# At the change of batches SyncE requests each row block's residual rows one turn by DMA later

## The chip, the cores and the metric

One core of a Trainium2 chip runs the kernel. Its engines are TensorE (PE), VectorE (DVE), ScalarE (ACT), GpSimd (POOL) and SyncE (SP), which here issues all DMAs. The metric is the device time of one execution in microseconds. Three runs of the kernel before took 2098.49, 2105.12 and 2109.47 us; the median is 2105.12.

## The reference

Two layers work on `x`, 2 batches of 512 rows by 1024. Each layer has a cross attention on a context of 1024 rows per batch and a feed-forward part, each with a layer norm ahead and the residual added behind:

```python
x = x + L0_xattn(layernorm(x), ctx, ...)   # fake-quantised product with ctx
x = x + L0_ffn(layernorm(x), ...)          # base product, LoRA weighted by a router
x = x + L1_xattn(layernorm(x), ctx, ctx, mask, wq, wk, wv, wo, 0)
x = x + L1_ffn(layernorm(x), ...)          # base product, LoRA of the best expert
```

The change lies in the third line. There 32 query heads of 128 columns attend over 8 key and value heads, with rotary positions and a softmax in float32:

```python
raw = einsum('bhqd,bhkd->bhqk', q, k) / sqrt(128)
attn = softmax(raw + mask)
out = einsum('bhqk,bhkd->bhqd', attn, v)   # then out @ wo, added to x
```

## The kernel before

The first stage, up to some 550 us, makes keys and values of both batches, the first attention and the first feed-forward part. The last stage, after the heads, is the second feed-forward part. Float32 operands are split into a high and a low part, and each product is three matmuls (`mm3`, lines 43 to 45).

Between them runs one loop over passes p = 0 to 65, written out by hand for each engine with the same four turns w = 0 to 3 per pass. Heads 0 to 31 belong to batch 0 and 32 to 63 to batch 1. The pass p does at once: the scores and softmax of head p (four row blocks of 128 queries, number n = 4p + w), the values of head p - 1, the query projection of head p + 2, and the output projection of a finished pair of heads. All engines wait for each other through semaphores; each runs its own list in order.

**The turn.** The softmax of block n ends with `p_lo` on VectorE (line 1499), which writes the low part of the probabilities into `pp`. SyncE then issues `turn_p(n)` (line 617), a DMA that transposes them into `pT`. The value product of a head on TensorE (`pT` by `vsb`) needs all four turns of that head. In pass p SyncE's turn w issues `turn_p(4p + w + 1)`, so the last turn that head 33 needs, number 135, is issued in (33, 2). `pp` has three buffers.

**The weight blocks.** At the start of a pass SyncE loads four weight blocks of 256 KB (`load_w`, line 593: two of `wq`, two of `wo`). ScalarE splits off the high part (line 1766), one block per turn, and GpSimd the low part. ScalarE's list in a turn is: `p_hi`, the split, the exponential of a later block.

**The residual rows.** `xa` (named `x_lo` in the trace) holds four row blocks of 128 by 1024 of the batch at work. In every pass VectorE adds half of an output projection to each block (`wo_add`, line 1150 of the trace, the helper `tt`), once per turn. Pass 33 adds the last half of batch 0. Then the blocks go to the scratch `x3_d` (line 728) and the rows of batch 1 come from the scratch `x2_d` into the same buffers (line 731), each transfer 512 KB. Pass 34 is the first that adds to the new rows, and in it VectorE waits for each block's load (`d_xa`). The old load may overwrite the buffer only when the store has landed, so SyncE waits for the store's semaphore `d_xs[w]` first. In pass 65 the same store lines run for batch 1, without loads.

**SyncE's list in pass 33**, in order: four weight loads; then for each w the turn `4*33 + w + 1`, a wait for VectorE's addition to block w, the store, the wait for the store, the load. Pass 34 starts with four weight loads again.

Four passes earlier, in pass 29, SyncE issues in each turn a 1 MB load of `hTa`, `hTb` or `hTc` (`load_h`, line 597) behind that turn's `turn_p`, without waiting for a landing.

Of the kernel before, what the change touches and what calls it, by code (L numbers as in the profile page):

```python
# [114 lines left out]
def build_in(nc, ctx, A, out):  # L115
# [3 lines left out]
    def signal(name, order, step=1):  # L119
        return Signal(nc, ctx, name, list(order), step)  # L120
# [6 lines left out]
    x2_d = nc.dram_tensor("x2_scratch", [8, 128, 1024], F32, kind="Internal").ap()  # L127
# [52 lines left out]
    xa = x_lo  # L180
# [135 lines left out]
    def has_wo(q):  # L316
        return 2 <= q < 66
# [147 lines left out]
    d_xa = [signal(f"d_xa{i}", [1], 16) for i in range(4)]  # L465
    d_xs = [signal(f"d_xs{i}", range(2), 16) for i in range(4)]
# [27 lines left out]
    def sync_program(e):  # L494
# [6 lines left out]
        def load(name, dst):  # L501
            e.dma_start(dst, A[name]).then_inc(d_const[name].sem, 16)
# [86 lines left out]
        def load_w(key):  # L589
            n = W_AT[key]  # L590
            if W_BEFORE[n] is not None:
                e.wait_ge(p_wlo.sem, p_wlo[W_BEFORE[n]])
            e.dma_start(araw[:, W_SLOT[n], :], w_src(key)).then_inc(d_ar[W_SLOT[n]].sem, 16)

        def load_h(b, w):
            e.wait_ge(d_khl[w // 2].sem, d_khl[w // 2]["h", 4 * b + 3])
            e.dma_start(f32(hT_part(w)), h_d[b, :, :, w // 2, :, w % 2 * 256:w % 2 * 256 + 256].rearrange(
                "p i l (k t) -> p i l k t", k=2)).then_inc(d_h[w].sem, 16)

        def load_k(G):  # L600
            if G < 16:
                if G > 1:
                    e.wait_ge(t_s.sem, t_s[16 * (G - 2) + 15])
                e.dma_start(f32(ksb[:, G % 2, :, :]), k_d[G]).then_inc(d_k[G % 2].sem, 16)

        def load_v(G):
            if G < 16:
                if G > 0:
                    e.wait_ge(t_av.sem, t_av[4 * (G - 1) + 3])
                e.dma_start_transpose(vsb[:, :, :], v_d[G].rearrange("p a b -> p (a b)")).then_inc(d_v.sem, 16)  # L610

        def turn_p(n):
            H, i = n // 4, n % 4
            e.wait_ge(v_pl.sem, v_pl[n])
            if H > 1:
                e.wait_ge(t_av.sem, t_av[H - 2])
            e.dma_start_transpose(turned(H)[:, :, i * 128:i * 128 + 128], pp[:, n % 3, :]).then_inc(d_pt[i].sem, 16)  # L617

        def load_mask(b, i):
            e.dma_start(mask[:, i, :], A["mask"][b * 4 + i]).then_inc(d_m[i].sem, 16)  # L620

        def load_x3(i):
            e.wait_ge(d_xs[i % 4].sem, d_xs[i % 4][i // 4])
            if i >= 3:
                e.wait_ge(v_y.sem, v_y[i - 3, 1])
            e.dma_start(x3[:, i % 3, :], x3_d[i]).then_inc(d_x3[i % 3].sem, 16)

        def load_up(k):
            if k > 2:
                up_done(e, UP_BEFORE[k])  # L630
            elif k == 0:

                e.wait_ge(p_wlo.sem, p_wlo[W_AT["o", 62, 1]])
            elif k == 1:
                e.wait_ge(p_qlo.sem, p_qlo.last)
            else:
                e.wait_ge(v_qr.sem, v_qr.last)
            e.dma_start(raw3(k), A["up"][k]).then_inc(d_r3[UP_SLOT[k]].sem, 16)
# [51 lines left out]
        for p in range(66):  # L690
            if p % 4 == 0:
                load_k(p // 4 + 1)
            if 0 < p and 2 * p + 6 < 128:
                load_w(("q", 2 * p + 6))
            if has_wo(p + 1) and p < 62:
                load_w(("o", p + 1, 0))
                load_w(("o", p + 1, 1))
            if 0 < p and 2 * p + 7 < 128:
                load_w(("q", 2 * p + 7))
            for w in range(4):  # L700
                if (p, w) == (63, 0):
                    e.wait_ge(v_max.sem, v_max[255])
                    load_x3(0)
                if (p, w) == (0, 3):
                    for o in range(2):
                        e.wait_ge(d_khl[o].sem, d_khl[o].last)
                if 4 * p + w + 1 < 256:
                    turn_p(4 * p + w + 1)
                if 61 <= p <= 63 and w == 2:
                    load_w(("o", p + 2, 0))  # L710
                    load_w(("o", p + 2, 1))
                if w == 0 and 1 <= p <= 64 and (p - 1) % 4 == 3:
                    load_v((p - 1) // 4 + 1)
                if p == 29:
                    e.wait_ge(t_q.sem, t_q[31, w])
                    load_h(1, w)
                if (p, w) in UP_LOAD_AT:
                    load_up(UP_LOAD_AT[p, w])
                for i in ([w + 2] if w < 2 and p == 31 else [w - 2] if w >= 2 and p == 30 else []):
                    e.wait_ge(v_max.sem, v_max[124 + i])  # L720
                    load_mask(1, i)
                if p == 63 and w == 2:
                    load_x3(1)
                    load_x3(2)
                if has_wo(p) and p % 32 == 1 and p > 1:
                    b = p // 32 - 1
                    e.wait_ge(v_xa.sem, v_xa[p, w])
                    e.dma_start(x3_d[4 * b + w], xa[:, w, :]).then_inc(d_xs[w].sem, 16)
                    if b == 0:
                        e.wait_ge(d_xs[w].sem, d_xs[w][0])  # L730
                        e.dma_start(xa[:, w, :], x2_d[4 + w]).then_inc(d_xa[w].sem, 16)
            if p == 62:
                e.wait_ge(t_q.sem, t_q.last)
                load("ag", ag_raw[:, :])
            if p == 63:
                e.wait_ge(v_lbz.sem, v_lbz["lbr"])
                load("lb", lbr[0:96, :])
            if p == 64:
                e.wait_ge(t_av.sem, t_av.last)
                load("eb", eb[:, :])  # L740
# [1240 lines left out]

    block = ctx.enter_context(nc.Block())
    block.sync(sync_program)
    block.tensor(tensor_program)
    block.vector(vector_program)
# [69 lines left out]
```

## Time and profile before

| | |
|---|---|
| runs | 2098.49, 2105.12, 2109.47 us |
| profiled execution | 2111.45 us, span 2109.7 us, 25557 instructions |
| mean granted clock | 0.991 of full |
| PE, PEld (weight load), DVE, ACT, POOL | 2039.2, 1526.8, 1614.9, 985.5, 708.4 us busy |
| DMA | 341.11 MB, 67.3% of 16 engines' span in SyncE's queue |
| chain that ended last | PE 81%, DVE 10%, DMA 4%, issue 2% |

Busy times are for one profiled execution. Engines overlap, so the shares do not add up to 100. Where a row in brackets ends with `[5.18 <-DMA pT<-pp]`, the engine stood idle 5.18 us before that instruction until the named DMA had landed. `SPq` rows are the DMA issues of SyncE's queue; their duration is the time for which the issue held SyncE, not the time to landing. A matmul's modelled duration is longer than the step from one to the next, because they are pipelined; the starts tell the pace.

### The profile page before, as it was taken

The page shows a single profiled execution, that of the slowest core. Times are in us where ns is not written, and L with a number is a line of the kernel's source. Part 1 is how long each engine was busy: PE and PEld are TensorE (multiplying, and loading weights), DVE is VectorE, ACT ScalarE, POOL GpSimd, SP SyncE. Part 2 cuts the span into 40 slices and gives each one's busy share as a digit, 9 for nine tenths or more (in the row PEclk, how much of TensorE's full clock was granted, in tenths as well). Part 3 has the DMA queues.
Part 4 walks back from the last instruction along what each step waited for, and adds up shares of the span by engine and source line. Part 5 has one row for each costly group of instructions (what it writes and reads, how often), then busy time and mean ns, then how long its engine had stood idle before and what let it go on. Part 6 is the DMA issues. An engine that isn't in the chain of part 4 may idle for free.

```text
span 2109.7 us, 25557 instructions
## 1 busy us (share of the span) xinstructions
PE 2039.2 (97%) x9140; PEld 1526.8 (72%) x9144; DVE 1614.9 (77%) x2903; ACT 985.5 (47%) x1402; POOL 708.4 (34%) x481
## 2 busy tenths in 40 slices
PE   8999999999989999999999998999999999999899
PEld 6777786877757777777777776777777777776587
DVE  5987797666678787887878788788787887878544
ACT  3231322222265565555556555555565555556300
POOL 1332232421134434343443433334434343443300
PEclk9999999999999999999999999999999999999899
DMA  7442543320988787786877998878787786877611
GB/s 275 156 151 88 191 152 108 131 100 38 329 186 184 142 171 170 149 187 138 184 165 146 188 244 207 194 159 177 150 166 174 149 188 137 183 152 144 180 65 70
DMA packets 654942, 341.11 MB, mean 162 GB/s; under 512 B 574720, under 2 KB 591360, under 8 KB 652768
## 3 DMA queue, kind: packets, MB, share of 16 engines
q1 hardware_dynamic: 654816, 339.48, 67.3%
q8 instruction: 73, 1.20, 0.2%
q14 instruction: 53, 0.43, 0.1%
HBM read 152.76 MB, written 44.04 MB: 93 GB/s over the span
## 4 chain that ended last, share of the span: by engine, by line
PE 81%; DVE 10%; DMA 4%; issue 2%; ACT 1%; POOL 1%; SPq 1%; DVEq 0%; ACTq 0%
PE ps L43 26%; PE ps L45 26%; PE ps L44 26%; PE ps L808 1%; DVE t_sb L1150 1%; DVE pp L1499 1%; DMA pT<-pp 1%; DMA araw<-in_wq 1%; DVE psb L1482 1%; SPq L617 1%; DMA raw<-in_ctxT 1%; DVE raw L1182 1%; DVE vhl_sb L1224 1%; DVE u_sb L1150 1%; POOL u_sb L1918 1%
## 5 line engine op out<-in xcount | busy, mean ns | idle before, releaser
L1807 ACT ACTIVATE psb<-psb,st 128x1024 f32<-128x1024 f32 x256 | 295.2, 1153 | 225.8 <-DVE st L1485 225.8
L1499 DVE SCALAR_TENSOR_TENSOR pp<-psb,st,pp 128x1024 f16<-128x1024 f32 x256 | 391.3, 1529 | 4.8 <-ACT pp L1814 2.8
L1482 DVE CUSTOM_DVE_ANT_0 psb<-ps,mask 128x1024 f32<-128x1024 f32 x256 | 313.4, 1224 | 95.0 <-PE ps L45 88.3
L1814 ACT ACTIVATE pp<-psb,st 128x1024 f16<-128x1024 f32 x256 | 293.8, 1148 | 146.6 <-DVE st L1494 143.7
L1942 POOL TENSOR_TENSOR wol<-araw,woh 128x512 fp32r<-128x512 f32 x128 | 167.0, 1305 | 441.5 <-ACT woh L1766 441.5
L1942 POOL TENSOR_TENSOR wql<-araw,wqh 128x512 fp32r<-128x512 f32 x128 | 165.1, 1290 | 339.3 <-ACT wqh L1766 339.3
L1150 DVE TENSOR_TENSOR x_lo<-ps,x_lo 128x512 f32<-128x512 f32 x264 | 181.0, 687 | 51.6 <-PE ps L45 51.4
L43 PE MATMUL ps<-ksb,qsb 128*128 128x512 f32 x512 | 201.3, 393 | 9.8 <-DVE st L1482 7.1
L43 PE MATMUL ps<-woh,osb 128*128 128x512 f32 x512 | 202.5, 396 | 8.5 <-DVE x_lo L1150 4.1
L43 PE MATMUL ps<-pT,vsb 128*128 128x512 f16 x512 | 195.9, 383 | 9.7 <-DMA pT<-pp 9.5
L45 PE MATMUL ps<-woh,osb 128*128 128x512 f32 x512 | 200.4, 391 | 0.0
L44 PE MATMUL ps<-wol,osb 128*128 128x512 f32 x512 | 200.3, 391 | 0.0
L44 PE MATMUL ps<-ksb,qsb 128*128 128x512 f32 x512 | 200.2, 391 | 0.0
L45 PE MATMUL ps<-ksb,qsb 128*128 128x512 f32 x512 | 200.1, 391 | 0.0
L43 PE MATMUL ps<-slots,wl 128*128 128x512 f32 x448 | 178.5, 398 | 20.2 <-DVE slots L1150 9.6
L44 PE MATMUL ps<-pT,vsb 128*128 128x512 f16 x512 | 195.1, 381 | 0.0
L45 PE MATMUL ps<-pT,vsb 128*128 128x512 f16 x512 | 194.8, 381 | 0.0
L44 PE MATMUL ps<-slots,wh 128*128 128x512 f32 x448 | 176.0, 393 | 0.0
L45 PE MATMUL ps<-slots,wh 128*128 128x512 f32 x448 | 176.0, 393 | 0.0
L1946 POOL TENSOR_TENSOR ua<-ua,ta 128x512 f32<-128x512 f32 x64 | 127.5, 1993 | 81.3 <-DVE ta L1150 81.3
L1504 DVE SCALAR_TENSOR_TENSOR osb<-ps,vsc,osb 128x512 fp32r<-128x512 f32 x64 | 48.1, 751 | 102.2 <-ACT osb L1822 102.2
L1800 ACT CAST qsb<-ua 128x512 fp32r<-128x512 f32 x64 | 39.7, 620 | 184.2 <-POOL ua L1946 184.2
(251 smaller groups left out, 4126.2 us busy)
## 6 DMA issues: line engine op xcount, KB each, us to landing
araw<-in_wq SPq DMA_DIRECT2D x128, 256.0 KB, 4.8
araw<-in_wo SPq DMA_DIRECT2D x128, 256.0 KB, 4.4
k_scratch<-khl SPq DMA_DIRECT2D x32, 512.0 KB, 3.6
ksb<-k_scratch SPq DMA_DIRECT2D x16, 1024.0 KB, 6.2
raw<-in_wv SPq DMA_DIRECT2D x16, 512.0 KB, 4.6
raw<-in_ctxT SPq DMA_DIRECT2D x16, 512.0 KB, 4.3
raw<-in_wk SPq DMA_DIRECT2D x16, 512.0 KB, 5.5
raw<-in_ctx SPq DMA_DIRECT2D x16, 512.0 KB, 4.7
```

The source lines that it names most:

```text
L43: e.matmul(dst, ll, rh, start=start, stop=False)
L44: e.matmul(dst, lh, rl, start=False, stop=False)
L45: return e.matmul(dst, lh, rh, start=False, stop=stop)
L1150: return e.tensor_tensor(dst, a, b, op)
L1482: e.tensor_tensor_reduce(out=psb[:, n % 3, :], in0=pair(n % 2 * 2), in1=mask[:, i, :], scale=1.0, scalar=LOWEST, op0=ALU.add, op1=ALU.max, ...
L1499: e.scalar_tensor_tensor(out=pp[:, r, 1024:2048], in0=psb[:, r, :], scalar=st[:, n // 4 % 4, 16 + i:17 + i], in1=pp[:, r, 0:1024], op0=ALU ...
L1504: e.scalar_tensor_tensor(out=osb[:, H % 3, 1, :], in0=bank(4), scalar=vsc[:, H // 4:H // 4 + 1], in1=f32(osb[:, H % 3, 0, :]), op0=ALU.mul ...
L1800: e.copy(qsb[:, H % 2, 0, :], ua[:, :]).then_inc(a_qhi.sem, 1)
L1807: e.activation(P, P, ACT.Exp, bias=c[:, 4 + i:5 + i], accum_out=c[:, 8 + i:9 + i]).then_inc(a_exp.sem, 1)
L1814: e.activation(pp[:, r, 0:1024], psb[:, r, :], ACT.Copy, scale=st[:, n // 4 % 4, 16 + i:17 + i]).then_inc(a_ph.sem, 1)
L1942: e.tensor_tensor(w_dst(key, 1), araw[:, W_SLOT[n], :], f32(w_dst(key, 0)), ALU.subtract).then_inc(p_wlo.sem, 1)
L1946: e.tensor_tensor(ua[:, :], ua[:, :], ta[:, :], ALU.add).then_inc(p_qu.sem, 1)
```

## The change

The wait for the store and the load of the new rows leave the branch of the store. They stand behind it under a condition on the number n = 4p + w, and for n = 133 to 136 they serve block r = n - 133. So block r is loaded one turn later: blocks 0 to 2 in turns 1 to 3 of pass 33, behind `turn_p(134)` to `turn_p(136)` and behind the store of the following block, and block 3 in turn 0 of pass 34, behind that pass's four weight loads and `turn_p(137)`. Each load still waits for its own block's store. No other engine's list changes.

```diff
                     b = p // 32 - 1
                     e.wait_ge(v_xa.sem, v_xa[p, w])
                     e.dma_start(x3_d[4 * b + w], xa[:, w, :]).then_inc(d_xs[w].sem, 16)
-                    if b == 0:
-                        e.wait_ge(d_xs[w].sem, d_xs[w][0])
-                        e.dma_start(xa[:, w, :], x2_d[4 + w]).then_inc(d_xa[w].sem, 16)
+                if 4 * 33 < 4 * p + w < 4 * 34 + 1:
+
+                    r = 4 * p + w - 4 * 33 - 1
+                    e.wait_ge(d_xs[r].sem, d_xs[r][0])
+                    e.dma_start(xa[:, r, :], x2_d[4 + r]).then_inc(d_xa[r].sem, 16)
```

## Rows read from the trace of the kernel before

**Rows 1.** The page, part 1: engine, busy us (share of the span), instructions
```profile
PE 2039.2 (97%) x9140; PEld 1526.8 (72%) x9144; DVE 1614.9 (77%) x2903; ACT 985.5 (47%) x1402; POOL 708.4 (34%) x481
```

**Rows 2.** All waits: engine, line, releaser, us in total, times, longest us
```profile
PE ps L43 <- DMA pT<-pp: 9.5, 6, 5.2
```

**Rows 3.** Timeline of PE, first value matmul of four heads: start us, duration us
```profile
1290.57 0.39 PE L43 MATMUL ps<-pT,vsb 128*128 128x512 f16 x1
...
1317.46 0.59 PE L43 MATMUL ps<-pT,vsb 128*128 128x512 f16 x1 [5.18 <-DMA pT<-pp]
...
1340.81 0.38 PE L43 MATMUL ps<-pT,vsb 128*128 128x512 f16 x1 [0.29 <-DMA pT<-pp]
...
1362.33 0.39 PE L43 MATMUL ps<-pT,vsb 128*128 128x512 f16 x1
```

**Rows 4.** Windows (us, busy by engine, granted PEclk, DMA share, GB/s)
```profile
1311.00:1312.00 1.00, 1.00 (x6) 0.73 (x4) 0.96 (x4) 0.32 (x1) 0.00 (x0) 1.00 0.00 0
...
1317.46:1325.00 7.54, 7.54 (x29) 3.60 (x30) 0.09 (x1) 1.43 (x3) 1.99 (x2) 0.82 0.80 224
```

**Rows 5.** Timeline of SyncE's queue at the change: start us, us held
```profile
1300.79 0.33 SPq L728 DMA_DIRECT2D x_scratch<-x_lo  x1
...
1303.41 0.33 SPq L731 DMA_DIRECT2D x_lo<-x_scratch  x1
...
1303.83 4.41 SPq L617 DMA_TRANSPOSE pT<-pp  x1
...
1308.28 0.58 SPq L728 DMA_DIRECT2D x_scratch<-x_lo  x1
...
1311.56 0.32 SPq L731 DMA_DIRECT2D x_lo<-x_scratch  x1
...
1311.98 3.21 SPq L617 DMA_TRANSPOSE pT<-pp  x1
...
1325.52 0.43 SPq L593 DMA_DIRECT2D araw<-in_wq  x1
```

**Rows 6.** Timeline of VectorE in the same period
```profile
1300.68 1.28 DVE L1499 SCALAR_TENSOR_TENSOR pp<-psb,st,pp 128x1024 f16<-128x1024 f32 x1
...
1302.79 0.69 DVE L1150 TENSOR_TENSOR x_lo<-ps,x_lo 128x512 f32<-128x512 f32 x1 [0.57 <-PE ps L45]
...
1305.49 1.28 DVE L1499 SCALAR_TENSOR_TENSOR pp<-psb,st,pp 128x1024 f16<-128x1024 f32 x1
...
1309.57 1.82 DVE L1499 SCALAR_TENSOR_TENSOR pp<-psb,st,pp 128x1024 f16<-128x1024 f32 x1
...
1311.57 0.68 DVE L1150 TENSOR_TENSOR x_lo<-ps,x_lo 128x512 f32<-128x512 f32 x1
```

**Rows 7.** Timeline of SyncE's queue four periods earlier
```profile
1215.50 0.59 SPq L597 DMA_DIRECT2D hTa<-h_scratch  x1
...
1217.13 4.18 SPq L617 DMA_TRANSPOSE pT<-pp  x1
```

**Rows 8.** Landings of line 617 (turns), from its summary
```profile
DMA to landing us min/median/max: 4.2/4.4/9.5
```

**Rows 9.** Timeline of PE four periods earlier: first value matmuls
```profile
1200.91 0.39 PE L43 MATMUL ps<-pT,vsb 128*128 128x512 f16 x1
...
1223.64 0.38 PE L43 MATMUL ps<-pT,vsb 128*128 128x512 f16 x1 [1.03 <-DMA pT<-pp]
...
1245.80 0.38 PE L43 MATMUL ps<-pT,vsb 128*128 128x512 f16 x1 [0.45 <-DMA pT<-pp]
```

**Rows 10.** The chain of waits, in order of time: start us, us, what
```profile
1325.52 4.15 DMA araw<-in_wq
```

**Rows 11.** Timeline of ScalarE: the split of a head's first weight block, twice
```profile
1234.95 0.62 ACT L1766 CAST wqh<-araw 128x512 fp32r<-128x512 f32 x1 [4.13 <-DMA araw<-in_wq]
...
1329.69 0.62 ACT L1766 CAST wqh<-araw 128x512 fp32r<-128x512 f32 x1 [3.78 <-DMA araw<-in_wq]
```

**Rows 12.** Landings of line 593 (weight blocks), from its summary
```profile
DMA to landing us min/median/max: 2.6/4.6/9.9
```

## The prediction

> **What bounds the kernel now.** I read the page's busy shares first, then the waits of PE, then the timelines of PE and SyncE around the change, and last the chain of waits. PE is busy for 97% of the span [rows 1], so a change pays only where PE stands still. Among PE's waits the one for the turned probabilities (`pT<-pp`, the DMA of line 617) comes to 9.5 us in 6 waits, and the longest is 5.2 us [rows 2]. That one wait lies exactly at the change.
>
> PE starts the value product of one head per loop pass p. These starts measure the period. From 1340.81 to 1362.33 it is 21.52 us, with no wait in it. From 1290.57 (pass 33) to 1317.46 it is 26.89 us, and from 1317.46 to 1340.81 it is 23.35 us [rows 3]. Against three periods of 21.52 (64.56) the 71.76 us from 1290.57 to 1362.33 hold **7.20 us of loss**. It consists of the 5.18 us wait, the 0.29 us wait one period on, and a low clock after the first: PE had stood still, and in the 7.54 us from 1317.46 its granted clock is 0.82 on the mean, so part of them ran at 1.2 instead of 2.4 GHz [rows 4]: 0.18 x 7.54 = 1.36 us. The sum is 6.83; 0.37 us is small change that I don't assign.
>
> Why PE waits there: SyncE does everything in order. In pass 33 it stores row block w, waits until that store has landed, loads the new rows into the same buffer, and only then issues the next turn. The store issued at 1308.28 is followed by the load at 1311.56 and the turn (number 135, the last that head 33 needs) at 1311.98 [rows 5]. Yet VectorE had finished that turn's source at 1305.49 + 1.28 = 1306.77 [rows 6]. So the turn was 5.21 us late, and PE's wait is 5.18 us. While SyncE waited, the DMA engines had nothing to do: their share is 0.00 from 1311 to 1312 [rows 4], one of four such holes, one for each store.
>
> **The change part by part.** *Removed:* four waits of SyncE for a store just issued. *Added:* none; the same four waits stand one turn later. *Moved:* four 512 KB loads, each behind one more turn, the last one into pass 34 behind that pass's weight loads and turn 137. The number of DMAs and bytes stays.
>
> 1. Turn 134. Its source is ready at 1300.68 + 1.28 = 1301.96 [rows 6], the store of block 0 went out at 1300.79 [rows 5], so it now starts at 1301.96 instead of 1303.83. A turn behind one 512 KB transfer held SyncE 3.21 to 4.41 us [rows 5]; I take 3.21, because the store ahead is under way for 1.2 us already. SyncE is free at 1305.2.
> 2. Store of block 1 (0.58), whose rows are ready at 1302.79 + 0.69 = 1303.48 [rows 6], then the load of block 0 (0.33). That load's wait costs nothing: the first store had let its load go by 1303.41 even before [rows 5]. SyncE is free at about 1306.2.
> 3. Turn 135 starts at 1306.77, when its source is ready. Now 1 MB (a store and a load) is ahead of it. The nearest row is a turn behind one 1 MB load four periods earlier: 4.18 us on SyncE [rows 7]. From the end of SyncE's part to PE's start it took 1317.46 - (1311.98 + 3.21) = 2.27 us [rows 3, 5]. So PE can start at 1306.77 + 4.18 + 2.27 = 1313.2. PE is through with the work before it at 1317.46 - 5.18 = 1312.28. The wait falls from 5.18 to about 0.9. The bounds are 1306.77 + 3.21 + 2.27 = 1312.25 (no wait) and, by the longest landing of any turn, 1306.77 + 9.5 = 1316.3 (a wait of 4.0) [rows 8].
> 4. The clock. After waits of 1.03 and 0.45 us four periods earlier [rows 9] the period lost little more than the waits themselves, so I set the 1.36 us to zero. If the wait stays at 4 us, I put it back in full.
> 5. What is late next: the weight loads of pass 34, which queue behind turn 136, store 3 and load 2. Turn 136's source is ready at 1309.57 + 1.82 = 1311.39 [rows 6], SyncE is free at 1311.0 + 0.9 = 1311.9, the turn holds it 4.2, store and load 0.9: the first weight load goes out at 1317.0 instead of 1325.52 [rows 5]. It lands 4.15 us later [rows 10], at 1321.2. ScalarE wants it at 1329.69 - 3.78 = 1325.91 before [rows 11], which is 8.45 us after PE's value start, or 7.1 without the low clock; now 1313.2 + 7.1 = 1320.3. A wait of 0.9 us there, where 3.78 cost PE 0.29 and 4.13 cost it 0.45 [rows 3, 9, 11]: nothing is left for PE. With the longest landing of a weight load, 9.9 us [rows 12], it would wait 6.6 and PE perhaps 3.
> 6. The loads' own consumers. In pass 33 VectorE's addition to block 1 starts at 1302.79, 12.2 us after the value start, and the one to block 3 at 1311.57, 21.0 after [rows 3, 6]. Block 0 comes ahead of block 1, but its load goes out at about 1306, 7 us before pass 34's value start. Block 3's goes out behind four weight loads (about 2 us) and turn 137 (about 4), at about 1324, for a read at 1313.2 + 21.0 = 1334. Even if it took a turn's longest 9.5 us it would only just be there.
>
> The whole block can be checked against a stretch where SyncE already issues 1 MB loads between turns without waiting: four periods earlier two periods took 1245.80 - 1200.91 = 44.89 us [rows 9], 1.85 more than 43.04. There 2 MB stand ahead of the last turn; here 1.5 MB. I take half of 1.85, **0.9 us left**, which is also what steps 3 to 5 give. The gain is 7.20 - 0.9 = **6.3 us**. Against the profiled execution: 2111.45 (span 2109.7 and 1.75 around it) - 6.3 = 2105.2. That execution is 6.3 us over the median of the three runs, 2105.12; from the median I forecast **2098.8**. Behind the block every engine follows its own list in the same order, and PE's 97% leave nothing to take the gain up, so it arrives at the end.
>
> **The rivals.** *The ring is full anyway.* The row first: turn 134 held SyncE 4.41 us behind a single 512 KB load [rows 5], so a turn does stand behind what was issued ahead of it. The Trainium skill, "DMA: Bandwidth & Descriptors", section "Queues, rings and completion order", has it that each DMA engine consumes one issuer's descriptors in ring order. By that the deferred load would delay every turn as the wait did; the trace agrees with the order. Its price, from rows: turn 135 at a landing of, say, 8 us (between 6.45 in step 3 and 9.5) reaches PE at 1314.8, a wait of 2.5, and if the clock falls too, 1.36 more; with 0.5 for late weights 4.4 of the 7.2 remain. Gain 2.8, time 2102.3. For this rival speaks the share of 0.80 in the 7.54 us from 1317.46 [rows 4]. Against it speaks the share of 0.00 while SyncE waited [rows 4]: that is room for the moved loads. Chance 0.16.
>
> *Slower: three late landings in a row.* Turns and weight loads that all take their longest would undo the gain. If turn 135 takes 9.5 us [rows 8], it holds SyncE 9.5 - 2.27 = 7.2 us, to 1314.0; store and load 0.9; turn 136 another 7.2 and store and load 0.9, so the first weight load goes out at 1323.0 and lands 9.9 us later [rows 12], at 1332.9. Before it landed at 1325.52 + 4.15 = 1329.67 [rows 10], and from there ScalarE, VectorE, the next turn and PE's value start followed. They would follow 3.2 us later: time 2105.12 + 3.2 = 2108.3. It decides where that load lands after 1329.67, so three landings in a row must come near the worst of their lines. Chance 0.03.
>
> *The waits were not what held the turns.* Then the time stays, 2105.1. Against it stands the source ready 5.21 us before the issue. Chance 0.04.
>
> The forecast itself has 0.77: a gain of 5.0 to 7.2.
>
> **How the numbers follow.** The three runs of before lie from 2098.49 to 2109.47, some 5 us on either side of the median, and a median of a few runs can miss by 4. Gains of 2.8 to 7.2 reach from 2097.9 to 2102.3, and the rival without a gain to 2105.1; with that spread I give 2091 to 2106. About 0.5% (10.5 us) is what a measurement of this kernel can tell from no change. No case gains 10.5 us, so faster than that needs luck of 4 us in the medians: 0.16. Slower by 10.5 has no mechanism here, only spread: 0.02. Within 0.5%: 0.82.
>
> **What would show it.** In the changed kernel's trace turns 134 and 135 start at about 1302 and 1306.8 of this time axis, as soon as VectorE's rows allow; the longest of PE's waits for `pT<-pp` is under 2 us; the clock stays at 1.00 through the block; three periods from pass 33 take about 65.5 us instead of 71.76; SyncE no longer waits at the load of line 731; and VectorE's additions of pass 34 wait for no load. It is wrong if a turn in this block holds SyncE over 6 us, if ScalarE waits over 4 us for the first weight block, or if an addition waits for block 3.

## The result, and the profile after

The changed kernel takes 2098.87 us in the median of 20 runs, the kernel before 2106.04 in 20 runs beside it. The ratio is 0.9965 with a 95% interval from 0.9957 to 0.9973: faster by 7.4 us, between 5.7 and 9.1. A second comparison gave 0.9979 (0.9971 to 0.9988), a gain of 4.4 us, between 2.5 and 6.1. Both intervals hold 5.7 to 6.1 us.

The change itself can be read off without that spread: TensorE's value starts in passes 33 to 36, on the time axis of the profile after (start us, duration us; the answer to [rows 3]).

```profile
1290.88 0.39 PE L43 MATMUL ps<-pT,vsb 128*128 128x512 f16 x1
...
1313.46 0.38 PE L43 MATMUL ps<-pT,vsb 128*128 128x512 f16 x1 [0.89 <-DMA pT<-pp]
...
1335.01 0.39 PE L43 MATMUL ps<-pT,vsb 128*128 128x512 f16 x1
...
1356.55 0.39 PE L43 MATMUL ps<-pT,vsb 128*128 128x512 f16 x1
```

From 1290.88 to 1356.55 it is 65.67 us; before it was 71.76. The wait for the last turn of head 33 went from 5.18 to 0.89 us, the 0.29 us wait one pass on is gone, and so is the low clock, as the windows show (us, busy by engine, granted PEclk, DMA share, GB/s; compare [rows 4]):

```profile
1311.00:1312.00 1.00, 1.00 (x6) 0.81 (x6) 0.97 (x4) 0.25 (x3) 0.00 (x0) 1.00 1.11 251
...
1313.46:1321.00 7.54, 7.54 (x35) 4.34 (x36) 5.90 (x10) 3.76 (x6) 4.03 (x3) 1.00 1.05 287
```

The share can exceed 1 in a short window, because a packet counts with its whole time in the window in which it starts. The DMA engines, which stood at a share of 0.00 from 1311 to 1312, are now busy there, and in the 7.54 us behind the wait the granted clock is 1.00 instead of 0.82. From 1290 to 1335, in a window that ends at different points of the two kernels' work, the share of the DMA engines (the last but one column) rose from 0.87, in the kernel before,

```profile
1290.00:1335.00 45.00, 39.81 (x173) 27.96 (x172) 31.25 (x56) 22.63 (x32) 15.41 (x11) 0.96 0.87 210
```

to 1.00 in the kernel after:

```profile
1290.00:1335.00 45.00, 44.11 (x197) 32.10 (x195) 36.48 (x68) 25.95 (x37) 17.36 (x12) 1.00 1.00 234
```

SyncE's queue in pass 33 and at the start of pass 34 (compare [rows 5]; lines 728 and 733 are the store and the load):

```profile
1301.09 0.33 SPq L728 DMA_DIRECT2D x_scratch<-x_lo  x1
...
1302.29 1.96 SPq L617 DMA_TRANSPOSE pT<-pp  x1
...
1304.29 1.07 SPq L728 DMA_DIRECT2D x_scratch<-x_lo  x1
...
1305.41 0.44 SPq L733 DMA_DIRECT2D x_lo<-x_scratch  x1
...
1307.10 4.08 SPq L617 DMA_TRANSPOSE pT<-pp  x1
...
1317.18 0.43 SPq L733 DMA_DIRECT2D x_lo<-x_scratch  x1
...
1317.65 0.86 SPq L593 DMA_DIRECT2D araw<-in_wq  x1
...
1325.22 0.58 SPq L733 DMA_DIRECT2D x_lo<-x_scratch  x1
```

and VectorE's rows that it follows:

```profile
1303.09 0.69 DVE L1152 TENSOR_TENSOR x_lo<-ps,x_lo 128x512 f32<-128x512 f32 x1 [0.57 <-PE ps L45]
...
1305.79 1.28 DVE L1501 SCALAR_TENSOR_TENSOR pp<-psb,st,pp 128x1024 f16<-128x1024 f32 x1
```

The store of block 0 is followed by turn 134 at 1302.29. The store of block 1 and the load of block 0 follow without a pause. Turn 135 is issued at 1307.10, when its source is ready (1305.79 + 1.28 = 1307.07). In the kernel before it was 1311.98. SyncE's waits for a store, in the kernel before (line, releaser, us in total, times, longest),

```profile
SPq L731 <- DMA x_scratch<-x_lo: 9.9, 4, 2.7
```

have no row left in the profile after. The first weight load of pass 34 goes out at 1317.65 instead of 1325.52. What is late next is that load: ScalarE waits for it 2.82 us (before: 3.78, [rows 11]), and no wait of TensorE follows from it in the next pass.

```profile
1323.38 0.62 ACT L1768 CAST wqh<-araw 128x512 fp32r<-128x512 f32 x1 [2.82 <-DMA araw<-in_wq]
```

### The profile page after: what moved, and what is told of

Its sections match the earlier page's. It is cut to its first block, busy times and chain, and to the rows that moved or that the text cites. A ratio compares the mean times of both kernels' runs of the same rounds, so it can differ in the third digit from the quotient of the medians.

```text
span 2100.6 us, 25557 instructions
## 1 busy us (share of the span) xinstructions
PE 2034.8 (97%) x9140; PEld 1526.6 (73%) x9144; DVE 1634.0 (78%) x2903; ACT 987.5 (47%) x1402; POOL 689.8 (33%) x481
## 4 chain that ended last, share of the span: by engine, by line
PE 76%; DVE 14%; DMA 4%; issue 2%; ACT 1%; POOL 1%; SPq 1%; DVEq 0%; ACTq 0%
PE ps L43 24%; PE ps L45 24%; PE ps L44 24%; DVE t_sb L1152 2%; PE ps L810 1%; DVE raw L1184 1%; DMA pT<-pp 1%; DVE vhl_sb L1226 1%; DVE pp L1501 1%; DVE tmp L1181 1%; DVE u_sb L1152 1%; DVE tmp L1184 1%; DVE wl L1152 1%; DVE vsc L1210 1%; DVE psb L1484 1%
## 5 line engine op out<-in xcount | busy, mean ns | idle before, releaser
L1501 DVE SCALAR_TENSOR_TENSOR pp<-psb,st,pp 128x1024 f16<-128x1024 f32 x256 | 408.9, 1597 | 4.8 <-ACT pp L1816 2.8
L1948 POOL TENSOR_TENSOR ua<-ua,ta 128x512 f32<-128x512 f32 x64 | 105.4, 1647 | 82.3 <-DVE ta L1152 82.3
L43 PEld LDWEIGHTS ps<-woh,osb 128*128 128x128 f32 x512 | 96.5, 188 | 36.4 <-issue 13.0
L43 PEld LDWEIGHTS ps<-ksb,qsb 128*128 128x128 f32 x512 | 96.6, 189 | 31.6 <-DVE st L1484 6.1
```

The lines of the kernel that those rows point to most:

```text
L43: e.matmul(dst, ll, rh, start=start, stop=False)
L1501: e.scalar_tensor_tensor(out=pp[:, r, 1024:2048], in0=psb[:, r, :], scalar=st[:, n // 4 % 4, 16 + i:17 + i], in1=pp[:, r, 0:1024], op0=ALU ...
L1948: e.tensor_tensor(ua[:, :], ua[:, :], ta[:, :], ALU.add).then_inc(p_qu.sem, 1)
```

## The experiments

Each kernel was run five rounds beside the kernel before on the same chip. The measure for the mechanism is the time of the three periods from pass 33 in one profiled execution, next to the ratio with its interval. A period without any loss is 21.52 to 21.54 us, so three are 64.6. The last turn that head 33 needs is number 135, for head 34 it is number 139; the third column has TensorE's waits for these two.

Two profiles of the kernel before differ by 0.74 us in this measure, two of the changed kernel agree to 0.01. The intervals of the ratios are 3.4 to 5.9 us wide, so the ratios don't order kernels that lie 1 or 2 us apart; there the text goes by one trace each.

| kernel | three periods | waits for turns 135, 139 | ratio to before (95%) |
|---|---|---|---|
| before, first profile | 71.76 | 5.18, 0.29 | |
| before against itself | 71.02 | 3.89, 0.52 | 0.9999 (0.9991 to 1.0008) |
| changed kernel | 65.67 | 0.89, none | 0.9965 (0.9957 to 0.9973) |
| changed kernel again | 65.67 | 0.92, none | 0.9979 (0.9971 to 0.9988) |
| no wait, old order | 65.76 | 0.98, none | 0.9969 (0.9957 to 0.9981) |
| waits, no loads | 65.98 | 1.23, none | 0.9976 (0.9966 to 0.9985) |
| only blocks 0, 1 late | 70.88 | 0.99, 3.40 | 1.0 (0.9989 to 1.001) |
| only blocks 2, 3 late | 70.38 | 3.91, none | 0.9994 (0.9984 to 1.0003) |
| two turns late | 67.05 | none, 1.85 | 0.9977 (0.9967 to 0.9986) |
| three turns late | 68.29 | none, 1.80 | 0.999 (0.9981 to 0.9999) |
| spread | 66.18 | none, 1.01 | 0.9987 (0.9979 to 0.9996) |
| block 2 ahead of turn 137 | 66.97 | none, 1.83 | 0.9975 (0.9966 to 0.9984) |
| loads from GpSimd | 67.50 | 2.73, none | 0.9983 (0.997 to 0.9996) |
| halves | 65.03 | none, none | 0.9958 (0.9944 to 0.9972) |

### The kernel before again

> The kernel before against itself, for a second profile and for what the comparison gives when nothing differs. In its first profile PE waited 5.18 us and turn 134 held SyncE 4.41 us; the kernel in which only blocks 2 and 3 are late has the same list up to turn 135, and there it was 3.91 and 3.30. If the wait of the kernel before varies from execution to execution, its second profile lies at 3.5 to 5.2 us and three periods from pass 33 take 70.2 to 71.8 us. Ratio 1.000 within 0.001.

Its second profile (TensorE's first value matmuls, then the window behind the wait):

```profile
1311.46 0.38 PE L43 MATMUL ps<-pT,vsb 128*128 128x512 f16 x1 [3.89 <-DMA pT<-pp]
...
1335.37 0.38 PE L43 MATMUL ps<-pT,vsb 128*128 128x512 f16 x1 [0.52 <-DMA pT<-pp]
```

```profile
1311.46:1319.00 7.54, 7.54 (x27) 3.44 (x28) 1.14 (x3) 1.09 (x2) 3.30 (x2) 0.77 0.83 227
```

The wait of the kernel before is 3.89 us here and 5.18 in the first profile. Most of the 1.29 us between them is turn 134, which held SyncE 3.29 us instead of 4.41. The granted clock behind it fell as before, to 0.77 on the mean, so 0.23 x 7.54 = 1.7 us went there. The loss in three periods is 71.02 - 64.56 = 6.5 us, not 7.2. So what the changed kernel gains in the block is 71.02 - 65.67 = 5.4 us against this profile and 6.1 against the first. The changed kernel's own second profile repeats its 65.67 us; the ratio expected for it was 0.9955 to 0.9975, and 0.9979 came.

### The wait or the bytes

```diff
 # e1: pass 33, batch 0
-e.dma_start(x3_d[4 * b + w], xa[:, w, :])...
-e.wait_ge(d_xs[w].sem, d_xs[w][0])
+e.wait_ge(d_m[w].sem, d_m[w][1])
+e.dma_start(x3_d[w], mask[:, w, :])...
 e.dma_start(xa[:, w, :], x2_d[4 + w])...
```

> The kernel before with one edit in pass 33: each store writes mask rows instead of the residual rows (same 512 KB, same place in SyncE's list, so batch 0's last residual is not saved), and so the load right behind it needs no wait for it. Theory A (SyncE's waits for the stores held the turns): the turn 135 is issued at about 1307.5 behind 1 MB, held 4.2 us, PE waits some 1.4 us, three periods from pass 33 take 66 us, time 0 to 1 us over the changed kernel. Theory B (what helped is that the load stands behind one more turn, since its bytes are in the turn's way in the ring): the order of the bytes is that of before, so PE still waits 4 to 5 us, three periods take 71 us, time as before.

SyncE's turn 135 and TensorE's value start in it:

```profile
1303.65 4.05 SPq L617 DMA_TRANSPOSE pT<-pp  x1
```

```profile
1309.81 0.38 PE L43 MATMUL ps<-pT,vsb 128*128 128x512 f16 x1 [0.98 <-DMA pT<-pp]
```

Turn 135 goes out at 1303.65 on this kernel's axis, whose pass 33 begins 3.4 us earlier than in the first profile of before. It is held 4.05 us, and TensorE waits 0.98 us. This kernel leaves out the saving of batch 0's last rows: its stores take the mask rows instead. Sizes and order of stores and loads are those of the kernel before, only the wait for the store is missing, and three periods take 65.76 us. Theory A holds and theory B falls: the load's place in the order is not what helped.

```diff
 # e2: pass 33, batch 0
 e.wait_ge(d_xs[w].sem, d_xs[w][0])
-e.dma_start(xa[:, w, :], x2_d[4 + w])...
```

> The kernel before with the four waits for the stores kept and the four loads left out (so batch 1 goes on with batch 0's rows). Theory A in its plain form (the wait alone is the cost): turn 135 starts only some 0.5 us earlier than in the kernel before, PE still waits over 4 us, time within 1 us of before. Theory A with the ring (the wait and the load behind it both cost, as a turn behind a load is held 3.2 to 4.4 us and a turn behind nothing 1.9): turn 135 starts at about 1309 and PE waits 0.8 to 1.5 us, time 4 to 6 us under before.

```profile
1300.67 1.75 SPq L617 DMA_TRANSPOSE pT<-pp  x1
...
1302.47 1.17 SPq L728 DMA_DIRECT2D x_scratch<-x_lo  x1
...
1306.18 1.97 SPq L617 DMA_TRANSPOSE pT<-pp  x1
```

```profile
1310.70 0.38 PE L43 MATMUL ps<-pT,vsb 128*128 128x512 f16 x1 [1.23 <-DMA pT<-pp]
```

This kernel leaves out the new rows, so batch 1 goes on with those of batch 0. The wait stays (the store at 1302.47, turn 135 only at 1306.18), but with no load in the queue turn 134 holds SyncE 1.75 us instead of the 3.29 and 4.41 of the two profiles before, turn 135 1.97 instead of 3.31 and 3.21, and TensorE's wait is 1.23 us. So the wait alone is not the cost either. The wait and the load behind it add up in one list: take away one of the two and the turn is in time but for about 1 us.

### Half of the change

```diff
 # e3: in the store's branch                # e4: likewise with w < 2
-if b == 0:
+if b == 0 and w > 1:
     wait for d_xs[w]; load block w
 # and one turn later, for the other two blocks
+if 4 * 33 < 4 * p + w < 4 * 33 + 3:        # e4: 4 * 33 + 2 < ... < 4 * 34 + 1
+    wait for d_xs[r]; load block r
```

> Only blocks 0 and 1 are loaded one turn later; blocks 2 and 3 are loaded right behind their store, with the wait, as before. Theory A: PE's wait for turn 135 is as in the changed kernel, about 0.9 us, but the two waits left hold turn 136 and the weight loads of pass 34; the first lands at about 1327.5, ScalarE waits 6 to 7 us for it, of which about 3.7 is free, and PE waits 2 to 3.5 us one period later, with or without a low clock. Gain over before 1.4 to 3.5 us. Rival (only what is ahead of turn 135 counts): gain as in the changed kernel, about 6 us.

TensorE waits 0.99 us for turn 135, as in the changed kernel. The chain of waits one pass later (start us, us, what), and TensorE's value start:

```profile
1316.55 3.59 DMA x_scratch<-x_lo
...
1320.53 4.08 DMA araw<-in_wq
...
1330.95 4.27 DMA pT<-pp
```

```profile
1335.46 0.58 PE L43 MATMUL ps<-pT,vsb 128*128 128x512 f16 x1 [3.40 <-DMA pT<-pp]
```

The store of block 3 is waited for, 3.59 us, then the weight load lands late, ScalarE has waited 7.06 us, and the last turn of head 34 is late: TensorE waits 3.40 us, and its granted clock in the 7.54 us behind that is 0.79. The direction was as expected, the size not: 70.88 us, a gain of at most 0.9 us, and the ratio shows none. I had left the clock open, and it took 1.55 us in the next period (23.09 instead of 21.54).

> Only blocks 2 and 3 are loaded one turn later; blocks 0 and 1 as before. Theory A: PE's wait of about 5.2 us for turn 135 stays, and the low clock behind it; the 0.3 us wait one period later goes. Three periods from pass 33 take 71 us. Gain over before 0.2 to 0.9 us. Rival (each of the four waits costs a like share): gain about 3 us.

```profile
1311.64 0.38 PE L43 MATMUL ps<-pT,vsb 128*128 128x512 f16 x1 [3.91 <-DMA pT<-pp]
```

The wait for turn 135 stays at 3.91 us, as in the second profile of before, and only the later one goes. Three periods take 70.38 us. So each half of the change gives between nothing and 1.4 us, and both together 5 to 6: while the first stall is there, ScalarE's weights have time to arrive behind it, and when it alone goes, the second one takes its place (3.40 us in the kernel with only blocks 0 and 1 late).

### How late is best

```diff
 # (pass, turn): blocks loaded, each behind a wait for its own store
-{(33, 1): [0], (33, 2): [1], (33, 3): [2], (34, 0): [3]}     # the changed kernel
+{(33, 2): [0], (33, 3): [1], (34, 0): [2], (34, 1): [3]}     # two turns
+{(33, 3): [0], (34, 0): [1], (34, 1): [2], (34, 2): [3]}     # three turns
+{(33, 2): [0], (33, 3): [1, 2], (34, 0): [3]}                # spread
+{(33, 2): [0], (33, 3): [1], (34, 0): [3]}, and [2] in (34, 0) ahead of turn 137
```

> Each load two turns later than its store: blocks 0 and 1 in turns 2 and 3 of pass 33, blocks 2 and 3 in turns 0 and 1 of pass 34. Ahead of turn 135 stands one store (512 KB) instead of a store and a load. Theory A: PE's wait for turn 135 goes from 0.9 us to 0 to 0.2, and blocks 2 and 3 land within 1 us of VectorE's additions to them, on either side. Time 0 to 1 us under the changed kernel. Rival (the rest of PE's wait is the store's, not the load's): PE's wait stays at 0.7 us or more.

TensorE's value start one pass later, and the turn that the chain has ahead of it:

```profile
1334.55 0.38 PE L43 MATMUL ps<-pT,vsb 128*128 128x512 f16 x1 [1.85 <-DMA pT<-pp]
```

```profile
1328.68 5.62 DMA pT<-pp
```

SyncE ahead of turn 139, and VectorE's row that makes this turn's source:

```profile
1324.51 3.45 SPq L617 DMA_TRANSPOSE pT<-pp  x1
...
1328.00 0.58 SPq L731 DMA_DIRECT2D x_lo<-x_scratch  x1
```

```profile
1325.91 1.42 DVE L1499 SCALAR_TENSOR_TENSOR pp<-psb,st,pp 128x1024 f16<-128x1024 f32 x1
```

The wait for turn 135 is gone, as expected. But 1.85 us came back one pass later. Turn 139's source was ready at 1325.91 + 1.42 = 1327.33; it went out at 1328.68, behind turn 138 and the load of block 3, and took 5.62 us to land, where the median of all turns is 4.4 [rows 8]. Blocks 2 and 3 landed 0.29 and 0.35 us after VectorE wanted them, but these additions come behind that source. I had looked for the loads' consumers only, and not for the next head's last turn.

> Each load three turns later than its store: block 0 in turn 3 of pass 33, blocks 1 to 3 in turns 0 to 2 of pass 34. Theory A with the consumers as the limit: block 1 goes out at about 1324.5 behind turn 137 and lands at about 1329, while VectorE wants it at 1325; VectorE waits some 3 to 4 us, the score maximum behind that addition is late and PE waits 2 to 4 us. Time 2 to 4 us over the changed kernel, still under or near before. Rival (the loads' landing leaves more room than that): time as the changed kernel.

VectorE's additions in pass 34:

```profile
1322.81 0.69 DVE L1150 TENSOR_TENSOR x_lo<-ps,x_lo 128x512 f32<-128x512 f32 x1 [3.97 <-DMA x_lo<-x_scratch]
...
1332.76 0.69 DVE L1150 TENSOR_TENSOR x_lo<-ps,x_lo 128x512 f32<-128x512 f32 x1 [1.88 <-DMA x_lo<-x_scratch]
```

VectorE waits 3.97 us for block 1, 0.29 for block 2 and 1.88 for block 3. TensorE's periods from pass 34 are 23.86, 22.89 and 22.39 us. This is the side on which later is too late: against the changed kernel 2.6 us are lost in the three periods and up to 0.85 in the next, within what was expected.

> Block 0 in turn 2 of pass 33, blocks 1 and 2 both in turn 3, block 3 in turn 0 of pass 34. Ahead of turn 135 stands one store, and no load is later than in the kernel with two turns but one. Theory A: PE's wait for turn 135 goes from 0.9 us to 0 to 0.2; the first weight load of pass 34 has one more load ahead of it, ScalarE waits 3 to 4.5 us and PE 0 to 0.5 one period later. Time 0 to 0.9 us under the changed kernel.

```profile
1316.02 6.43 DMA araw<-in_wq
```

Further on in the chain stands VectorE's low part of the probabilities for turn 139, beside GpSimd's split of a weight block:

```profile
1326.39 1.29 POOL L1942 TENSOR_TENSOR wol<-araw,woh 128x512 fp32r<-128x512 f32 x1 [1.92 <-ACT woh L1766]
...
1326.48 2.28 DVE L1499 SCALAR_TENSOR_TENSOR pp<-psb,st,pp 128x1024 f16<-128x1024 f32 x1
```

With two loads directly ahead of the weights the first weight load takes 6.43 us; ScalarE waits 3.49 us and TensorE 1.01. The expectation of 0 to 0.5 was too small: I had taken the free part from the kernel before, where 3.78 us cost TensorE 0.29 behind a low clock. The chain shows a price that I had not looked for. The late split brings GpSimd's instruction to the same moment as VectorE's, which takes 2.28 us; in the changed kernel they start 1.07 us apart (1327.31 and 1328.38), and VectorE's takes 1.30. That puts 0.98 us into the chain, about as much as TensorE's wait. The kernel before has the same slow instruction (2.26 us at 1333.73) at a wait of 0.29, and no run tries it by itself, so how much of the 1.01 us it makes stays open.

> Block 0 in turn 2 and block 1 in turn 3 of pass 33, block 2 in turn 0 of pass 34 ahead of turn 137, block 3 in turn 0 behind it. So only one store stands ahead of turn 135, nothing but the weights and block 2 ahead of turn 137, and no load within two turns ahead of turn 139, the last that head 34 needs (in the kernel with two turns that load is what made PE wait 1.85 us). Theory A (a turn that is the last of its head may have no load right ahead of it): PE's waits in passes 33 and 34 are under 0.3 us, three periods from pass 33 take 64.6 to 65.2 us, 0.5 to 1.1 us under the changed kernel; ratio to before 0.995 to 0.998. Rival (the 0.9 us comes back at another place whatever the order, as the bytes do not fit): three periods stay at 65.6 us or more.

SyncE's turn 137, the load of block 3 and turn 138:

```profile
1319.58 7.39 SPq L617 DMA_TRANSPOSE pT<-pp  x1
...
1327.02 0.58 SPq L734 DMA_DIRECT2D x_lo<-x_scratch  x1
...
1327.70 3.68 SPq L617 DMA_TRANSPOSE pT<-pp  x1
```

Theory A failed here and the rival holds. No load stands right ahead of turn 139, yet TensorE waits 1.83 us: turn 137 holds SyncE 7.39 us behind the weights and block 2, and block 3's load and turns 138 and 139 queue up behind it. The transfers that leave one turn's way stand in another's.

### Another queue for the loads

```diff
 # gpsimd_program, behind split_w, turns 1 to 3 of pass 33 and turn 0 of pass 34
+e.wait_ge(d_xs[r].sem, d_xs[r][0])
+e.dma_start(xa[:, r, :], x2_d[4 + r, ...])...
 # and no loads on SyncE
```

> The four loads, one turn later as in the changed kernel, are issued by GpSimd instead of SyncE, each with its wait for the store, behind GpSimd's split of that turn. Theory A (the load holds the next turn because it stands ahead of it in SyncE's own queue): turns 134 to 136 hold SyncE about 2 us instead of 4, PE's wait for turn 135 goes from 0.9 us to 0 to 0.3, three periods take 64.6 to 65.1 us. Rival (the DMA engines are shared, so the bytes are in the way from whatever queue): the turn's landing stays as late, three periods take 65.5 us or more. GpSimd's own work could also be slowed by the issue; then VectorE or PE waits for GpSimd.

Turn 135 in the chain ahead of TensorE's value start:

```profile
1302.66 7.96 DMA pT<-pp
```

The same turn in the changed kernel:

```profile
1307.10 6.12 DMA pT<-pp
```

GpSimd's issue of block 0's load, and TensorE's value start:

```profile
1301.09 0.70 POOL L1963 DMA_DIRECT2D x_lo<-x_scratch  x1
```

```profile
1310.87 0.38 PE L43 MATMUL ps<-pT,vsb 128*128 128x512 f16 x1 [2.73 <-DMA pT<-pp]
```

Theory A failed here too: the rival holds, and by more than it asked. Turn 135 is issued when its source is ready, with only a store ahead of it in SyncE's queue; it holds SyncE 4.32 us and lands after 7.96 us, against 4.08 and 6.12 in the changed kernel. Counted from TensorE's value start in pass 33, the load goes out at 1301.09 - 1286.44 = 14.65 us, in the changed kernel at 1305.41 - 1290.88 = 14.53, and the turn at 16.22 in both. So the moments are the same and only the issuer differs: the bytes are in the way from either queue. The Trainium skill says so in "DMA: Bandwidth & Descriptors", section "Issuing engines are not separate DMA queues": DMAs issued by different engines run on the same 16 DMA engines and interleave. This trace agrees; why the turn fared worse, and not alike, is not settled.

### Fewer bytes ahead of the turn

```diff
-e.dma_start(xa[:, r, :], x2_d[4 + r])                          # at the change's places
+e.dma_start(xa[:, r, 0:512], x2_d[4 + r][:, 0:512])
+# (34, 2): r = 0, 1 and (34, 3): r = 2, 3, behind turns 139 and 140
+e.dma_start(xa[:, r, 512:1024], x2_d[4 + r][:, 512:1024])
 # and VectorE's additions of pass 35 wait for the second halves
```

> Pass 34 adds only to columns 0 to 511 of the new rows and pass 35 to the others. Here each load of the changed kernel, at its place, fetches only columns 0 to 511 (256 KB), and the other halves follow behind turns 139 and 140 (blocks 0 and 1, then 2 and 3). Same bytes in all, spread over two more turns. Theory A with the DMA engines as the limit (share 1.00 in the changed kernel from 1290 to 1335): turn 135 holds SyncE about 3 us instead of 4.1, PE's wait falls from 0.9 us to 0 to 0.3 and none comes in pass 34; three periods from pass 33 take 64.6 to 65.1 us, 0.5 to 1.1 us under the changed kernel, ratio to before 0.995 to 0.998. Rival (any later load costs at the turns it then precedes, as in the kernels with other orders): pass 34 or 35 loses 0.5 us or more and the sum is 65.6 or more.

SyncE's turn 135 and TensorE's value start:

```profile
1303.88 2.95 SPq L617 DMA_TRANSPOSE pT<-pp  x1
```

```profile
1309.20 0.39 PE L43 MATMUL ps<-pT,vsb 128*128 128x512 f16 x1
```

Turn 135 is held 2.95 us, and TensorE doesn't wait for a turn in either pass: three periods take 65.03 us, of which 0.4 is one of the longer periods described at the end. The ratio is 0.9958 (0.9944 to 0.9972). In its one trace it beats the changed kernel by 0.64 us; the two ratios come from different comparisons, and their intervals overlap, so that it is the faster of the two is not shown.

## Why the prediction was right, and where its steps missed

The time, 2098.8 forecast, is 2098.87 measured, but the agreement to 0.1 us is luck. The forecast started from a median of 2105.12 that 20 runs put at 2106.04, and its gain of 6.3 us was 0.9 less than the 7.2 between the medians: the two errors cancel. The second comparison has the changed kernel at 2103.15, beside 2107.55, a gain of 4.4 us. The block itself gained 5.4 to 6.1 us by the traces. The mechanism is shown by the runs and not only by the sum: without the wait (65.76 us) and without the load (65.98) the block is within 0.3 us of the changed kernel's (65.67).

- *Seven microseconds are lost in the block.* Right for that execution. A second one gave 6.5: the turn behind the load held SyncE 3.3 us and not 4.4.
- *The holes.* The share of the DMA engines before is 0.00 from 1303.10 to 1304.30, 1311.10 to 1312.50, 1318.00 to 1319.30 and 1324.80 to 1326.10, so there were four, as read. But most of each lies behind the issue of the load (1303.41, 1311.56, 1318.43, 1325.15). Of SyncE's waits the engines stood idle for the last 0.3 to 0.5 us; ahead of that they were at work, with a share of 1.01 from 1308.90 to 1311.10.
- *Steps 1 and 2, turn 134 and the first load.* Turn 134 started as computed (1302.29, its source ready at 1302.26). It held SyncE 1.96 us and not the 3.21 I took. The term was too large because its rows were turns some 0.4 us behind a load; this one is 1.20 us behind a store, and there it held 1.89 to 2.03 us in the other kernels with this order too. SyncE was free at 1305.9, so nothing came of it.
- *Step 3, turn 135.* Issued with its source, held 4.08 us (4.18 taken), 2.28 us from there to TensorE (2.27 taken), a wait of 0.89 us (0.9 forecast).
- *Step 4, the clock.* It stayed at 1.00. In the experiments it stayed there behind waits of 0.92 to 2.73 us for a turn and fell to 0.79, 0.77 and 0.77 on the mean behind those of 3.40, 3.89 and 3.91.
- *Step 5, the weight loads.* The issue at 1317.65 was forecast for 1317.0, but the load took 1323.38 - 1317.65 = 5.7 us to land and not 4.15: the term was taken from a load ahead of which the DMA engines had been idle (a share of 0.01 from 1324.60 to 1325.52), and here their share is 1.04 from 1314.00 to 1317.65. ScalarE waited 2.82 us instead of 0.9. TensorE lost nothing, as forecast: the free part held 2.82 us. At 3.49 us, in the spread kernel, TensorE waited 1.01.
- *Step 6, the loads' consumers.* No addition waited. Block 3's load went out at 1325.22 and not 1324, as turn 137 held SyncE 5.07 us and not about 4. The kernel with three turns shows the wait that the step looked for.
- *0.9 us left of 7.2.* Measured 65.67 - 64.56 = 1.1. That the stretch four passes earlier gave so near a figure is in part luck: no row supports the half of 1.85, and by the bytes (1.5 of 2 MB) it would have been 1.4. The 0.9 of step 3 stands by itself.
- *The ring is full anyway.* This rival failed for the change itself, but what it says of bytes in the way is seen in the last microsecond: four other orders and another queue all took longer than the changed kernel, 66.18 to 68.29 us, and only the halves, with fewer bytes in the pass, were shorter in their trace. Not all of that is the ring: the kernel with three turns lost its time at VectorE's additions, and the spread kernel has VectorE's slow instruction in its chain.

The prediction's own check, that the gain arrives at the end, holds only within a few microseconds. From pass 36 to pass 62 the changed kernel took 562.28 us in one profile and 565.05 in the other, the kernel before 564.24 and 564.95.

## What to carry to other kernels

A wait in an issuing engine's list delays whatever stands behind it: here the waits for a store, with the load behind each, delayed transposes that had nothing to do with them. Put the dependent transfer behind the next independent one, far enough that its wait is already met, and no further than its consumer allows. Before counting the gain of one such wait, ask which wait comes next in the same list: here each half of the change was worth almost nothing alone.

## What the runs showed that I had not expected

Periods without any wait for DMA come in two lengths, 21.54 and about 21.92 us, in all these kernels. VectorE's low part of the probabilities and GpSimd's sum for the rotary positions start within 0.05 us of each other. In the profile after, one of them takes twice its time, VectorE's (2.39) here:

```profile
1316.09 2.39 DVE L1501 SCALAR_TENSOR_TENSOR pp<-psb,st,pp 128x1024 f16<-128x1024 f32 x1
```

and GpSimd's at 1403.35, but not at 1316.13:

```profile
1316.13 1.26 POOL L1948 TENSOR_TENSOR ua<-ua,ta 128x512 f32<-128x512 f32 x1 [1.15 <-DVE ta L1152]
...
1403.35 2.37 POOL L1948 TENSOR_TENSOR ua<-ua,ta 128x512 f32<-128x512 f32 x1 [1.15 <-DVE ta L1152]
```

In that profile all 19 of the long periods have the slow GpSimd sum and all 37 short ones the fast one. In the other profiles a slow sum doesn't always cost the 0.4 us, and a long period has it with one exception. From pass 36 to 62 the changed kernel had 6 long periods in its first profile and 13 in its second, the kernel before 11 and 13, so the number doesn't follow the change; between the two profiles of the changed kernel it goes with 2.8 us. The Trainium skill, "SBUF — State Buffer", section "Who interferes with whom", states that the two engines share a pair of ports as an exclusive lock, that a VectorE instruction with two inputs in SBUF contends with a GpSimd instruction that reads SBUF, and that the order of issue decides which one blocks. The rows agree in that one of the two takes about twice its time. Which one is first they don't show: at 1316.09 VectorE starts 0.04 us ahead of GpSimd by the profile and is the slow one all the same.
